# Mode mixing unrolled, with its first weights loaded a stage earlier and the layer weights made inside it

## The diff under test

Three buffers for the mixing's weights now live through both spectral stages, and GpSimd's queue issues the loads of parts 0 to 2 (6 MB) at the start of the forward stage. The mixing's loops are unrolled. A step's spectrum is stored in four transfers of 64 KB, into a DRAM layout with a row per parity and output channel, and the inverse reads that layout. The layer weights are loaded by ScalarE's queue at the start of the mixing, multiplied by TensorE after part 2, and cut and copied by VectorE after steps 5 and 7; their own stage is gone. `Weights` holds the same tiles and lists of transfers as the stage did.

```diff
@@ -106,7 +106,7 @@
 
 
 
-def spectral_forward(nc, sems, x, consts, F):
+def spectral_forward(nc, sems, x, consts, F, w, WT, w_first):
 
     with Stage(nc, sems, "fw") as s:
         X = s.sb("x", [P, 2, C, W])
@@ -143,6 +143,11 @@
                         alone(sp, passed)
                         for c in range(0, C, 8):
                             sp.dma_start(X[:, k, c:c + 8], one(x, 2 * i + k).rearrange("c h w -> h c w")[:, c:c + 8]).then_inc(x_in[k], 16)
+
+            @block.gpsimd
+            def _(g):
+                for n in range(NW):
+                    load_modes(g, w, WT, w_first[n], n)
 
             @block.vector
             def _(v):
@@ -260,95 +265,98 @@
                     image(n, False)
 
 
-def spectral_mix(nc, sems, w, F, spec):
-
-
-    NP = M1 // 2
-    CH = 4
+NW, CH = 3, 4
+
+
+def load_modes(eng, w, WT, landed, n):
+
+    for q in range(4):
+        for x in range(2):
+            src = w[q].rearrange("c o (n x) y -> n c o (x y)", x=CH)
+            eng.dma_start(WT[32 * q:32 * q + 32, n % NW, 16 * x:16 * x + 16],
+                          src[n][:, 16 * x:16 * x + 16]).then_inc(landed, 16)
+
+
+def spectral_mix(nc, sems, w, F, spec, WT, w_first, d, wt):
+
+
+    NP, NM, HALF = M1 // 2, M1 // CH, CH // 2
     with Stage(nc, sems, "mx") as s:
-        WT = s.sb("w", [P, 2, C, CH * M2])
         FC = s.sb("fc", [P, 2, CH * M2, 2, 2 * B])
         out = s.sb("out", [P, 2, 4, M2 // 2, B])
         ps = [s.ps(f"m{k}", [P, 512]) for k in range(2)]
-        w_in = [s.sem(f"w_in{k}") for k in range(2)]
-        passed, f_in, full, read, sent = s.sem("passed"), s.sem("f_in"), s.sem("full"), s.sem("read"), [s.sem(f"sent{k}") for k in range(2)]
+        zeroed, f_in, full, read, sent = s.sem("zeroed"), s.sem("f_in"), s.sem("full"), s.sem("read"), [s.sem(f"sent{k}") for k in range(2)]
+        w_in = [s.sem(f"w_in{k}") for k in range(NW)]
+        made = Weights(s, d, wt)
         with s.block() as block:
             @block.sync
             def _(sp):
-                def load(n, k):
-                    for q in range(4):
-                        for x in range(2):
-                            src = w[q].rearrange("c o (n x) y -> n c o (x y)", x=CH)
-                            sp.dma_start(WT[32 * q:32 * q + 32, k, 16 * x:16 * x + 16],
-                                         one(src, n)[:, 16 * x:16 * x + 16]).then_inc(w_in[k], 16)
-                for k in range(2):
-                    load(k, k)
-                with sp.Fori(1, M1 // CH // 2) as i:
-                    for k in range(2):
-                        sp.wait_ge(full, (2 * i + k - 1) * (CH // 2))
-                        alone(sp, passed)
-                        load(2 * i + k, k)
+                for n in range(NW, NM):
+                    sp.wait_ge(full, HALF * (n - NW + 1))
+                    load_modes(sp, w, WT, w_in[n % NW], n)
 
             @block.gpsimd
             def _(g):
-                def spread(k, src):
-
+                for k in range(2):
+                    for h in range(2):
+                        g.memset(FC[64 * h:64 * h + 64, k, :, 1 - h, :], 0.0).then_inc(zeroed, 1)
+                for n in range(NM):
+                    k = n % 2
+                    if n >= 2:
+                        g.wait_ge(full, HALF * (n - 1))
                     for h in range(2):
                         r = slice(64 * h, 64 * h + 64)
-                        g.tensor_copy(FC[r, k, :, h, :], src[r].rearrange("p m r b -> p m (r b)")).then_inc(f_in, 1)
-
-                for k in range(2):
-                    for h in range(2):
-                        g.memset(FC[64 * h:64 * h + 64, k, :, 1 - h, :], 0.0).then_inc(f_in, 1)
-                for k in range(2):
-                    spread(k, F[:, k * CH * M2:(k + 1) * CH * M2])
-                with g.Fori(1, M1 // CH // 2) as i:
-                    for k in range(2):
-                        g.wait_ge(full, (2 * i + k - 1) * (CH // 2))
-                        alone(g, passed)
-                        spread(k, F[:, bass.ds((2 * i + k) * (CH * M2), CH * M2)])
+                        g.tensor_copy(FC[r, k, :, h, :], F[r, n * CH * M2:(n + 1) * CH * M2].rearrange("p m r b -> p m (r b)")).then_inc(f_in, 1)
 
             @block.tensor
             def _(pe):
-                pe.sem_inc(read, 2)
-                with pe.Fori(0, M1 // CH // 2) as i:
-                    for k in range(2):
-                        pe.wait_ge(w_in[k], 128 * (i + 1))
-                        pe.wait_ge(f_in, 4 + 2 * (2 * i + k + 1))
-                        for j in range(CH // 2):
-                            n = (2 * i + k) * (CH // 2) + j
-                            pe.wait_ge(read, n + 1)
-                            alone(pe, passed)
-                            for y in range(M2 // 2):
-                                for g in range(4):
-                                    m = (2 * j + g // 2) * M2 + 16 * (g % 2) + y
-                                    mm = pe.matmul(ps[j % 2][32 * g:32 * g + 32, 32 * y:32 * y + 32], WT[:, k, :, m],
-                                                   FC[:, k, m].rearrange("p h f -> p (h f)"), start=True, stop=True)
-                            mm.then_inc(full, 1)
+                pe.wait_ge(zeroed, 4)
+                for n in range(NM):
+                    k = n % 2
+                    if n < NW:
+                        pe.wait_ge(w_first[n], 128)
+                    else:
+                        pe.wait_ge(w_in[n % NW], 128 * (n // NW))
+                    pe.wait_ge(f_in, 2 * (n + 1))
+                    for j in range(HALF):
+                        i = HALF * n + j
+                        if i >= 2:
+                            pe.wait_ge(read, i - 1)
+                        for y in range(M2 // 2):
+                            for g in range(4):
+                                m = (2 * j + g // 2) * M2 + 16 * (g % 2) + y
+                                mm = pe.matmul(ps[i % 2][32 * g:32 * g + 32, 32 * y:32 * y + 32], WT[:, n % NW, :, m],
+                                               FC[:, k, m].rearrange("p h f -> p (h f)"), start=True, stop=True)
+                        mm.then_inc(full, 1)
+                    if n == 2:
+                        weights_products(pe, made)
+                    if n == 3:
+                        weights_turn(pe, made)
 
             @block.vector
             def _(v):
-                with v.Fori(0, NP // 2) as i:
-                    for k in range(2):
-                        n = 2 * i + k
-                        v.wait_ge(full, n + 1)
-                        v.wait_ge(sent[k], 128 * (i + 1))
-                        v.tensor_copy(out[:, k], ps[k][:].rearrange("p (y x b) -> p x y b", x=4, b=B)).then_inc(read, 1)
+                for i in range(NP):
+                    v.wait_ge(full, i + 1)
+                    if i >= 2:
+                        v.wait_ge(sent[i % 2], 64 * (i // 2))
+                    v.tensor_copy(out[:, i % 2], ps[i % 2][:].rearrange("p (y x b) -> p x y b", x=4, b=B)).then_inc(read, 1)
+                    if i == 5:
+                        weights_parts(v, made)
+                    if i == 7:
+                        weights_finish(v, made)
 
             @block.scalar
             def _(a):
+                weights_loads(a, made)
+                for i in range(NP):
+                    a.wait_ge(read, i + 1)
+                    dst = spec[i].rearrange("(par o) (x kh f) -> par kh o x f", par=2, x=4, kh=2)
+                    for g in range(4):
+                        a.dma_start(dst[g // 2, g % 2], out[32 * g:32 * g + 32, i % 2].rearrange("o x y b -> o x (y b)")).then_inc(sent[i % 2], 16)
+                    if i == 5:
+                        weights_scalar(a, made)
                 for k in range(2):
-                    a.sem_inc(sent[k], 128)
-                with a.Fori(0, NP // 2) as i:
-                    for k in range(2):
-                        a.wait_ge(read, 2 * i + k + 3)
-                        dst = one(spec, 2 * i + k).rearrange("(par hl o) (r kh f) -> par kh o hl r f", par=2, hl=2, r=2, kh=2)
-                        for g in range(4):
-                            for h in range(2):
-                                a.dma_start(dst[g // 2, g % 2, :, h],
-                                            out[32 * g:32 * g + 32, k, 2 * h:2 * h + 2].rearrange("o r y b -> o r (y b)")).then_inc(sent[k], 16)
-                for k in range(2):
-                    a.wait_ge(sent[k], 128 + 128 * (NP // 2))
+                    a.wait_ge(sent[k], 64 * (NP // 2))
 
 
 def spectral_inverse(nc, sems, x, spec, consts, bias, x1, gstat):
@@ -386,13 +394,13 @@
                 sp.dma_start(bs[:], bias.partition_broadcast(P)).then_inc(c_in, 16)
 
                 def load(n, k):
-                    src = spec.rearrange("j (par hl n o) f -> n par hl j o f", par=2, hl=2, o=OC)
```

(226 more changed lines are left out.)

## The program it belongs to

```python
# x: (8, 32, 128, 128) f32; w1, w2: complex (32, 32, 32, 32), stored as four real tensors
# x = x + layer(group_norm(x)); the first layer:
x_ft = jnp.fft.rfft2(x)
out_lo = jnp.einsum('bixy,ioxy->boxy', x_ft[:, :, :M1H, :M2H], w1)
out_hi = jnp.einsum('bixy,ioxy->boxy', x_ft[:, :, -M1H:, :M2H], w2)
out = jnp.fft.irfft2(out_ft, s=(h, w)) + bias     # out_ft: zeros but for out_lo and out_hi
...
# later layers: a graph convolution, a deformable convolution whose branches are fused by
# fus_w (32 x 96), and a convolution whose 3x3 taps are made from freq_weight
```

## Where the time went without the edit

| | |
|---|---|
| median of 3 runs | 4157.36 us (4155.54 to 4163.12) |
| the profiled execution | 4156.66 us, span 4155.0 us |
| TensorE busy | 3589.3 us, 86% |
| VectorE, ScalarE, GpSimd busy | 2631.0, 2255.0, 1785.9 us |
| DMA | 473.99 MB, mean 114 GB/s |
| mode mixing | 223.8 us (first weight load) to 345.2 us (inverse's first load) |
| layer weights | 555.0 to 601.3 us |

### Its profile

One profiled execution on the slowest core, in us unless ns is written; L12 is line 12 of the kernel. 1 busy time (PEld: TensorE's weight loads), 2 busy tenths in 40 slices (PEclk: granted clock), 3 DMA queues, 4 the chain that ended last, 5 costly groups with the idle time before them and its releaser, 6 DMA issues. The chain is left out here.

```text
span 4155.0 us, 149460 instructions
## 1 busy us (share of the span) xinstructions
PE 3589.3 (86%) x64719; PEld 2226.0 (54%) x64719; DVE 2631.0 (63%) x4231; ACT 2255.0 (54%) x2886; POOL 1785.9 (43%) x1689
## 2 busy tenths in 40 slices
PE   6833549799999877199999999999999999999879
PEld 5733435333333322066666666666666666666523
DVE  5403736534434245377878878778787787887775
ACT  5600105334334244077777777777777777777643
POOL 0031214322222123155656556565565565655644
PEclk9966659899999988599999999999999999999989
DMA  4295749655665366312113122121222221311276
GB/s 104 61 183 142 200 86 211 172 200 168 194 207 173 132 248 243 78 54 77 58 37 89 53 72 60 49 78 55 59 70 61 73 61 39 90 50 49 90 250 188
DMA packets 399202, 473.99 MB, mean 114 GB/s; under 512 B 51384, under 2 KB 329656, under 8 KB 383964
## 3 DMA queue, kind: packets, MB, share of 16 engines
q1 hardware_dynamic: 381832, 443.95, 37.2%
q0 software_dynamic: 5376, 16.78, 1.2%
q10 hardware_dynamic: 11392, 4.34, 0.6%
HBM read 267.03 MB, written 197.92 MB: 112 GB/s over the span
## 5 line engine op out<-in xcount | busy, mean ns | idle before, releaser
L1636 POOL TENSOR_SCALAR df_t<-df_t 128x1024 f32<-128x1024 f32 x1024 | 1067.5, 1043 | 890.8 <-ACT df_t L1690 890.7
L1690 ACT ACTIVATE df_t<-df_a 128x1024 f32<-128x1024 f32 x1024 | 1049.8, 1025 | 650.7 <-PE df_a L1781 650.7
L1710 DVE TENSOR_SCALAR df_t<-df_d 128x1024 f32<-128x1024 f32 x1024 | 1247.5, 1218 | 115.8 <-PE df_d L1781 115.5
L1833 PE MATMUL df_o<-df_t,df_zs 128*32 128x128 f32 x36864 | 1221.0, 276 | 0.7 <-DVE df_u L1728 0.7
L1833 PEld LDWEIGHTS df_o<-df_t,df_zs 128*32 128x32 f32 x36864 | 945.8, 110 | 321.9 <-issue 191.2
L1814 PE MATMUL df_z<-df_wz,df_x 32*128 32x288 f32 x4096 | 775.3, 454 | 6.1 <-POOL df_x L1656 5.8
L1696 ACT ACTIVATE df_zs<-df_z 128x576 f32<-128x576 f32 x1024 | 661.5, 646 | 7.6 <-PE df_z L1814 7.6
L1716 DVE TENSOR_SCALAR df_t<-df_s 128x512 f32<-128x512 f32 x512 | 354.1, 692 | 259.1 <-PE df_s L1781 258.8
L1781 PE MATMUL df_d<-df_ix,net_sel 7*128 7x512 bf16 (+1 forms) x2048 | 485.8, 380 | 0.0
L1781 PE MATMUL df_a<-df_ix,net_sel 7*128 7x512 bf16 (+1 forms) x2048 | 398.5, 386 | 0.6 <-DVE df_zt L1743 0.6
L1814 PEld LDWEIGHTS df_z<-df_wz,df_x 32*128 32x128 f32 x4096 | 307.6, 183 | 11.4 <-POOL df_x L1656 6.7
(11 more groups left out here) (253 smaller groups left out, 5137.4 us busy)
## 6 DMA issues: line engine op xcount, KB each, us to landing
fw_x<-in_x SPq DMA_DIRECT2D x32, 512.0 KB, 6.5
iv_x<-in_x SPq DMA_DIRECT2D x64, 256.0 KB, 4.6
x<-iv_x POOLq DMA_DIRECT2D x64, 256.0 KB, 5.1
gc_x<-x SPq DMA_DIRECT2D x64, 256.0 KB, 8.0
y<-gc_o SPq DMA_DIRECT2D x32, 512.0 KB, 4.0
md_y<-y SPq DMA_DIRECT2D x16, 1024.0 KB, 9.2
md_x<-x SPq DMA_DIRECT2D x64, 256.0 KB, 9.8
x<-md_x SPq DMA_DIRECT2D x8, 2048.0 KB, 13.6
```

Source lines behind the costliest of these rows:

```text
L1636: g.tensor_scalar(t, t, 1.0, 0.0, ALU.min, ALU.max).then_inc(clipped, 1)
L1690: act.activation(t, ps_a[:], ACT.Relu).then_inc(a_read, 1)
L1710: v.tensor_scalar(t, ps_d[:], 0.0, 1.0, ALU.max, ALU.min).then_inc(d_read, 1)
L1833: mm = pe.matmul(ps_o[32 * q:32 * q + 32, 0:P], Zs[:, n % 2, q, 32 * k:32 * k + 32], T[:, n % 2, slot(k), P * q:P * q + P], start=(start a ...
```

## A guess before measuring

The mixing was taken as bound by ScalarE's store issues, afterwards by data movement or TensorE at much the same time. Sum: 4157 - 46 (layer weights' stage) - 33 (mixing) + 8 (first image) = 4086 us, range 4066 to 4106.

## Measured

Change in run time: -0.36%.

The changed kernel takes 4145.06 us (median of 8 runs, 4136.86 to 4155.24) against 4158.62 us for the kernel before beside it: a ratio of 0.9964, with a 95% interval of 0.995 to 0.9977. It is 13.6 us faster where 71 were forecast, and lies outside the forecast range.

What follows compares the result with a forecast made beforehand.

Steps and rivals of the forecast that it cites:

- The layer weights' own stage goes: Layer weights' stage, from 554.97 to the graph convolution's first load at 601.26: removed outright, 46.3 us saved.
- The early weights cost the first image 8 us: Start of the forward stage: 6 MB of weights share with the 2 MB first image (9.5 us); say 8 us added.
- The mixing becomes 33 us shorter: Mixing: from about 236 us, last store at 310 and inverse at 312 where it was 345.20; 33 us less.
- the stores bound it: Mixing before: ScalarE issues 128 stores back to back, about 0.8 us each, filling the stage; 64 would bind no more.
- What ends the stage next: Mixing after: 67 us of transfers at 226 GB/s, or TensorE's 33 us mixing, 27 us products and some waits on VectorE.
- The forecast's other side: Whole kernel: 6 MB ahead (27 us), products (27) and copies (9) on the path, stores give nothing: 4174 us; slower 0.02.

## Afterwards

### Why the prediction was wrong

It forecast 4086 us, and 4145.06 was measured. Two things cost the gain. The 6 MB of weights that GpSimd's queue loads beside the first images kept the first image back from 12.61 to 46.03 us, and the mixing began 34.7 us later, where 8 were allowed. And the mixing became 3.1 us shorter, not 33, as TensorE stood idle for 39.5 us between its steps while its unrolled instructions were fetched, with the products of the layer weights (18.3 us with their copies) in the same chain. The forecast's sum had three terms.

**The layer weights' own stage goes: 46 us.** Right. It took 46.3 us, and with the stage put back (and the products out of the mixing) the kernel was 30 us slower than the changed one; in its profile that is 46.0 for the stage less 18.3 that the mixing gained.

**The early weights cost the first image 8 us: this step failed first, by 27 us.** It supposed that 6 MB of weights and 2 MB of image would share the DMA engines evenly, so that the image takes at most twice its 9.5 us. From 2 to 42 us the weights moved 6.25 MB and the images 1.71 MB. GpSimd's queue moves packets of 3.3 KB and SyncE's of 0.49 KB, and the first image was whole only when the weights were through: 46.03 us against 12.61. The mixing began 34.7 us later. With the same loads on ScalarE's queue, in packets of 0.5 KB, the first image came at 25.71 us and the kernel took 4136.27 us; with GpSimd's loads held back until two images were in, the first came at 12.64 us and the kernel took 4120.35. Even that is not free, as the third image then waits 13.06 us. So two suppositions failed. The split was not even: packets of one size made the mixing begin 12.3 us earlier. And an even split does not cost 8 us: with it the mixing still began 22.5 us later than before, as the second image was late as well (49.09 us against 27.38).

The Trainium skill ("DMA: Bandwidth & Descriptors", section "Queues, rings and completion order") says that each DMA engine goes round its queues in turn and drains a whole packet from one before it switches. By that rule 3.3 KB against 0.49 KB per turn would be 87% for the weights, and the trace agrees: from 15 to 25 us, with work in both queues, they took 1.77 of 2.04 MB, 87%, at 542 packets to 541. Over 2 to 42 us it was 78%, as at the start the images' packets were more.

**The mixing becomes 33 us shorter: it became 3.1 shorter.** That the stores bound it was right: with the stores halved alone it fell from 121.45 to 101.5 us, and the kernel to 4143.49 us (ratio 0.9963), as much as the whole change gives. What ends the stage next was right in kind, TensorE's chain, and mis-sized in one term, its waits. The sum gave the chain some 74 us (236 to 310 us): 33 of mixing, 27 of products and some 14 of waits. It took 101.7: 61.2 of work and 40.5 of waits. Of these 39.5 us are waits that the sum had nothing for, TensorE's for its own instructions.

The mixing was unrolled, so each step's 256 instructions are one 16 KB block that comes through the DMA engines the weights use (17 such packets, 4 when looped): mostly 4 to 5 us while weights load, 1.6 when none do. That these gaps are instruction fetches is shown by a loop: with the layer weights out of the mixing and TensorE's first six parts run in two passes, the first pass had gaps of 4.3 to 5.4 us while weights loaded, the second began with three steps without one, and 10 packets were fetched in place of 16. The 39.5 us are not what a loop would give back, though. The mixing of that kernel took 93.3 us against 100.1 unrolled, as TensorE then waited for stores and weights; a loop with the products in place was not run.

The pieces, one after another, from the mixing times of one profile each: stores halved -20.0 us, TensorE unrolled +1.9, the third buffer, the rest of the unrolling and 6 MB loaded early -3.3, products and copies put in +18.3, together -3.1. With the same code the mixing took 118.4 to 119.9 us in three profiles (the early loads as they are, on ScalarE's queue, and held back), so the two small pieces are hardly more than that spread. But the early loading of 6 MB, which cost 34.7 us at the start, gave nothing near that back in the mixing. One reason is that the first matmul came 11.4 us after the stage's start, and 13.0 before, as it now waits for GpSimd to zero and fill the buffers of the transformed input.

The Trainium skill ("Runtime: NRT & Kernel Launch", section "Instruction fetch mechanics") states refills in 16 KiB blocks of 256 instructions, and the trace agrees: 0.28 MB came in 17 packets. It calls the cost of crossing a block mostly hidden; here it was not, as 128 matmuls take 2.1 us while under DMA load one block followed the last only after about 7 us; the measurement decides.

**Left out of the sum: the inverse, +4.5 us.** The forecast had no term for it. In the changed kernel and the six experiments, all with the new spectrum layout, it took 211.0 to 215.8 us against 209.8 in the one profile of before. With the stores and their layout changed alone it took 214.9. That points to the layout, but one profile of before does not show that it is the cause.

By stages: 46.3 + 3.1 us saved, 34.7 lost to a first image that came late behind GpSimd's weights, 4.5 lost in the inverse, which leaves 10.1 us at the graph convolution's start in the profiles; the medians differ by 13.6. Against the forecast the start is 27 us short, the mixing 30 and the inverse 4.5.

The forecast's other side named both lines of failure (6 MB ahead of the first image, products on the mixing's path) and gave them 4174 us with small odds; the first of them happened in full (33.4 us for its 27), the second by half (18.3 us for its 36), and the stores did give back 20 us, which it denied.

### What to carry to other kernels

Transfers put into an "idle" early stage still compete with the stage's first loads, which nothing hides: issue them behind those, and look at the size of the packets of each queue before supposing an even share. Ask too what they win where they were: here the stage they were taken from began with another wait nearly as long. Before unrolling a loop of short matmuls, compare the time of 256 instructions with the time a block of them takes to arrive while data is moving; here the loop had no such gaps after its first pass, and unrolling it was cheap only where something else was late. When a change has several parts, price each by what binds after the others: halving the stores alone gave here as much as all of it.

### What the runs showed of the hardware beyond this

- With both queues in small packets the DMA engines moved 241 GB/s from 2 to 42 us, with GpSimd's larger packets 199 GB/s; small packets were not the slower ones here.
- A loop body of 1,536 instructions on TensorE (three parts, six steps of 256) ran the first three steps of its second pass without a gap between them, so at least those 768 instructions had stayed from the first; the 10 packets of 16 KB fetched in that stage are six for the body and four for the unrolled rest, which says that all of it had stayed.
- In the kernel before, ScalarE's queue took a median of 0.585 us to issue a store of 32 KB, and with the stores halved 0.586 us for one of 64 KB (0.622 in the changed kernel): what counted in issuing was the number of transfers.
